# Experts by token lists: each half's tokens sorted by expert, tiles of 128 rows in float32, rows fetched back and added

**Profiler page.** How to read it: one execution, slowest core, us unless ns; L and a number is a source line. 1 busy time by engine, 2 the same in 40 slices (tenths; PEclk the granted TensorE clock), 3 DMA queues, 4 the chain that set the end, 5 groups by cost and what they waited for, 6 DMA issues and landing times. The chain is left out here.

```text
span 1572.4 us, 46810 instructions
## 1 busy us (share of the span) xinstructions
PE 1518.8 (97%) x15504; PEld 1318.1 (84%) x15504; DVE 1103.3 (70%) x3822; ACT 834.5 (53%) x2045; POOL 754.1 (48%) x766
## 2 busy tenths in 40 slices
PE   6899999999999999999899997979999999999998
PEld 5688888888888888888777786858888888888887
DVE  6477777777777777778898883596655555655555
ACT  4676777777777777777577306522333333333332
POOL 2386776767767667677312372232323333232332
PEclk9999999999999999999999998999999999999999
DMA  5411212211111112111000001000000000000003
GB/s 178 124 56 46 57 44 56 56 44 57 48 52 55 45 56 57 44 55 32 3 1 1 2 1 31 11 11 11 11 20 10 10 10 10 11 19 10 0 0 107
DMA packets 38998, 57.03 MB, mean 36 GB/s; under 512 B 5728, under 2 KB 20064, under 8 KB 38944
## 3 DMA queue, kind: packets, MB, share of 16 engines
q1 hardware_dynamic: 37136, 54.88, 12.0%
q10 hardware_dynamic: 1808, 1.45, 0.3%
HBM read 50.02 MB, written 6.29 MB: 36 GB/s over the span
## 5 line engine op out<-in xcount | busy, mean ns | idle before, releaser
L1663 POOL TENSOR_TENSOR ex_h_lo<-ex_h,ex_h_hi 128x512 fp32r<-128x512 f32 x128 | 167.4, 1308 | 383.4 <-ACT ex_h_hi L1595 383.4
L637 ACT ACTIVATE at_prob<-at_prob,at_least 128x257 f32<-128x257 f32 x512 | 257.0, 503 | 140.2 <-DVE at_least L768 140.2
L692 POOL TENSOR_TENSOR at_prob<-at_prob,at_inv 128x514 f32<-128x514 f32 x256 | 264.5, 1044 | 81.9 <-DVE at_inv L776 72.4
L1729 DVE SCALAR_TENSOR_TENSOR g_x_tok<-ex_yp,e_weight,g_x_tok 128x256 f32 (+1 forms) x512 | 212.7, 478 | 105.5 <-PE ex_yp L82 105.3
L686 POOL TENSOR_TENSOR c_ctx_lo<-c_ctx_raw,c_ctx_hi 128x1028 fp32r<-128x1028 f32 x63 | 151.1, 2398 | 123.2 <-ACT c_ctx_hi L629 123.2
L768 DVE CUSTOM_DVE_ANT_0 at_prob<-at_sc,c_mask_add 128x257 f32<-128x257 f32 x512 | 198.9, 422 | 0.0
L1595 ACT ACTIVATE ex_h_hi<-ex_h 128x512 fp32r<-128x512 f32 x128 | 80.9, 632 | 190.5 <-DVE ex_h L1722 190.5
L80 PE MATMUL at_pj<-c_wh,c_ctx_hi 128*128 128x256 f32 x512 | 162.8, 318 | 0.0
L80 PE MATMUL ex_yp<-ex_w_hi,ex_h_hi 128*128 128x256 f32 x544 | 154.9, 285 | 5.2 <-issue 2.7
L81 PE MATMUL ex_yp<-ex_w_hi,ex_h_lo 128*128 128x256 f32 x544 | 154.6, 284 | 0.0
L82 PE MATMUL ex_yp<-ex_w_lo,ex_h_hi 128*128 128x256 f32 x544 | 154.6, 284 | 0.0
(11 more groups left out here) (274 smaller groups left out, 4002.9 us busy)
## 6 DMA issues: line engine op xcount, KB each, us to landing
c_ctx_raw<-in_ctxT SPq DMA_DIRECT2D x64, 514.0 KB, 4.0
e_w_raw<-in_w_exp SPq DMA_DIRECT2D x17, 384.0 KB, 3.1
g_x_tok<-in_x SPq DMA_DIRECT2D x8, 512.0 KB, 10.8
out<-g_x_tok SPq DMA_DIRECT2D x8, 512.0 KB, 2.9
vw<-f_vw_sb SPq DMA_DIRECT2D x32, 64.0 KB, 1.7
at_vw<-vw SPq DMA_DIRECT2D x128, 16.0 KB, 1.6
r_conv<-in_W_in SPq DMA_DIRECT2D x2, 512.0 KB, 4.5
r_w_out<-in_W_out SPq DMA_DIRECT2D x1, 512.0 KB, 4.7
```

Source lines behind the costliest of these rows:

```text
L637: nc.scalar.activation(prob[:, b, g, :], prob[:, b, g, :], ACT.Exp, bias=least[b][:, g:g + 1], scale=-1.0, accum_out=total[b][:, g:g + 1]) ...
L692: nc.gpsimd.tensor_tensor(prob[:, b, 2 * h:2 * h + 2, :], prob[:, b, 2 * h:2 * h + 2, :], inv[b][:, 2 * h:2 * h + 2].unsqueeze(2).to_broad ...
L1663: nc.gpsimd.tensor_tensor(h_lo[slot][:, :], h[ipar][:, :], h_hi[slot][:, :].bitcast(F32), ALU.subtract).then_inc(S["h_lo_ready"], 1)
L1729: last = nc.vector.scalar_tensor_tensor(out=xt, in0=yp[ipar][:, t, :], scalar=c["weight"][:, bass.ds(ti, 1), bass.ds(e, 1)].rearrange("p a ...
```

**Timings so far.**

- median of 3 runs: 1574.84 us (1573.77 to 1576.13)
- profiled execution: 1574.43 us, span 1572.4 us
- mean granted TensorE clock: 0.988
- busy, share of the span: PE, PEld: 97%, 84%
- DVE, ACT, POOL: 70%, 53%, 48%
- transfers: 57.03 MB, mean 36 GB/s

**Reference program.**

```python
x = x + xattn(layernorm(x), ctx_1024, ...)
x = x + recurrence(layernorm(x), ...)
x = x + ffn(layernorm(x), ...)

def ffn(x):                     # x: 4096 x 256
    scores = sigmoid(x @ gate_w.T)                      # 16 experts in 4 groups
    choice = scores + e_bias
    # the 2 groups with the largest sums of their best two, then the best 4 experts of them
    topk_idx = top_k(where(group_mask, choice, 0), 4)
    w = take_along_axis(scores, topk_idx);  w = 2.5 * w / (w.sum(-1) + 1e-20)
    g, u = x @ gate_proj[e].T, x @ up_proj[e].T         # 256 -> 128, for each expert e
    out[e] = (silu(g) * u) @ down_proj[e].T             # 128 -> 256
    y = sum over the 4 chosen e of w * out[e]
    return y + (silu(x @ sg.T) * (x @ su.T)) @ sd.T     # the shared expert
```

**Change tried.** The attention, the recurrence and the experts become one program block, and the shared expert's first steps are placed in the recurrence's last blocks. The shared expert stays as it was in arithmetic. The tokens are taken in two halves of 2,048. For each half VectorE finds the four experts of each token, TensorE counts the tokens of each expert before each token, and from this each token gets four slots in a list that is sorted by expert, with each expert's part rounded up to tiles of 128 rows, 80 tiles per half. GpSimd scatters the normalised rows into the list in device memory by indirect transfers of 128 rows (64 per half). The tiles are loaded in pairs, transposed by TensorE, multiplied in plain float32 by the weights of the tile's expert (all experts' weights lie on chip; the tile's expert comes from a register) and stored. GpSimd then gathers each token's four rows back (64 indirect transfers per half), and VectorE adds them with their weights. The lists in device memory are zeroed during the attention stage, by two transfers of 384 KB in each of its 31 turns.

```diff
 # attention stage, SyncE: zeros to the lists
+    def fill(sp, j):
+        for i in range(HALVES):
+            sp.dma_start(a[f"xd{i}"][bass.ds(j * FILL, FILL), :].rearrange("(t p) d -> p t d", p=P),
+                         c["zeros"].unsqueeze(1).to_broadcast([P, FILL // P, DM])).then_inc(c["fill_done"], 16)
...
 # moe, SyncE: tiles in and out, in pairs
+        def load(p):
+            if p == 0:
+                sp.wait_ge(S["su_ready"], NB)
+            if p % HP == 0:
+                sp.wait_ge(sent[p // HP], HT * TOPK * 16)
+            wait(sp, S["xt_ready"], p - 3)
+            rows = slice(p % HP * 2 * P, (p % HP + 1) * 2 * P)
+            sp.dma_start(xs[p % 4].rearrange("p (t d) -> p t d", t=2),
+                         a[f"xd{p // HP}"][rows, :].rearrange("(t p) d -> p t d", p=P)).then_inc(xs_in[p % 4], 16)
...
+        for p in range(NP):
+            load(p)
+            if p >= 5:
+                store(p - 5)
...
 # moe, TensorE: the shared expert with the counts in it, then the pairs of tiles
+            if b == HALF_AT + 2:
+                pe.wait_ge(S["routed"], SLOTS)
...
+        rows_back(0)
+        for p in range(NP):
+            if p % REGS == 0:
+                offsets(p)
+            if p + 1 < NP:
+                rows_back(p + 1)
+            if p > 1:
+                down(p - 2)
+            if p > 0:
+                hidden_back(p - 1)
+            gate_up(p)
...
+        def gate_up(p):
+            pe.wait_ge(S["xs_ready"], p + 1)
+            wait(pe, S["h_ready"], p - 1)
+            for t in range(2):
+                for ci in range(CH):
+                    n0 = (ci * 2 + t) * P
+                    last = nc.tensor.matmul(gu[p % 2][:, t * DM:(t + 1) * DM], xst[p % 2][:, n0:n0 + P],
+                                            weights[:, bass.ds(at[2 * p + t] + ci * DM, DM)], start=ci == 0,
+                                            stop=ci == CH - 1)
+            last.then_inc(S["g_ready"], 1)
...
 # moe, GpSimd: after the low parts of the shared expert's eight blocks
+        def send(i):
+            pool.wait_ge(S["routed"], 3 * i + SLOTS)
+            pool.wait_ge(S["xn_ready"], (i + 1) * HALF_AT)
+            for t in range(HT):
+                b, k0 = i * HALF_AT + t // TPB, t % TPB * DM
+                for k in range(TOPK):
+                    n = t * TOPK + k
+                    pool.indirect_dma_start(
+                        out=a[f"xd{i}"], out_offset=bass.IndirectOffsetOnAxis(ap=slot_of[i][:, n:n + 1], axis=0),
+                        in_=xn_of(b)[:, k0:k0 + DM], in_offset=None).then_inc(sent[i], 16)
+
+        def fetch(i):
+            pool.wait_ge(sent[1], HT * TOPK * 16)
+            for k in range(4):
+                pool.wait_ge(ys_out[k], USED + (i + 1) * HP // 4 * 16)
+            for t in range(HT):
+                ti = i * HT + t
+                wait(pool, S["x_ready"], ti - 3)
+                for k in range(TOPK):
+                    n = t * TOPK + k
+                    pool.indirect_dma_start(
+                        out=back[ti % 4][:, k * DM:(k + 1) * DM], out_offset=None, in_=a[f"yd{i}"],
+                        in_offset=bass.IndirectOffsetOnAxis(ap=slot_of[i][:, n:n + 1], axis=0)
+                        ).then_inc(back_in[ti % 4], 16)
+
+        pool.wait_ge(c["fill_done"], FILL_DONE)
+        for i in range(HALVES):
+            send(i)
+        for i in range(HALVES):
+            fetch(i)
...
 # moe, VectorE: the lists of a half, then the pairs, and the rows fetched back
+            shared_hidden(b)
+            if b == HALF_AT:
+                choose(0)
+                assign(0)
+        shared_add(NB - 2)
+        shared_add(NB - 1)
+        choose(1)
+        assign(1)
...
+        for p in range(NP):
+            if p > 1:
+                rows_out(p - 2)
+            hidden(p)
+            if p >= HP + 7 and (p - HP - 7) % 2 == 0 and (p - HP - 7) // 2 < HT:
+                combine((p - HP - 7) // 2)
+        rows_out(NP - 2)
+        rows_out(NP - 1)
+        for ti in range(HT, NT):
+            combine(ti)
```

More of the change, by code:

```diff
@@ L14 @@
 F32R = mybir.dt.float32r
+U32, I32 = mybir.dt.uint32, mybir.dt.int32
 ACT = mybir.ActivationFunctionType
@@ L39 @@
 PAIRS = BATCH // 2
+TOPK = 4
+HALVES = 2
+HT = NT // HALVES
+HALF_AT = NB // HALVES
+ST = 80
+WE = 3 * DM
+REGS = 4
+USED = 16
+FILL = 3 * P
+FILL_TURNS = PAIRS // 2 - 1
+FILL_DONE = FILL_TURNS * HALVES * 16
 PK = 2 * KEYS
@@ L101, in sem, with front @@
         return self.ctx.enter_context(self.nc.semaphore(f"{self.tag}_{name}"))
[L105 to L123, removed]
+def front(nc, a, c, mk):
     with ExitStack() as ctx:
@@ L145, in front @@
         vp = m.ps("vp")
-        x_in = [m.sem(f"x_in{n}") for n in range(NB)]
-        w_in = [m.sem(f"w_in{i}") for i in range(3)]
+        x_in = [mk.sem(f"x_in{n}") for n in range(NB)]
+        w_in = [mk.sem(f"w_in{i}") for i in range(3)]
         vw_out = [m.sem(f"vw_out{i}") for i in range(4)]
-        S = {k: m.sem(k) for k in ("mask_in", "last_in", "o_in", "b_in", "ctx_in0", "made", "eps_made", "chain", "stat",
+        S = {k: mk.sem(k) for k in ("mask_in", "last_in")}
+        c["loaded"] = x_in + w_in + [S["mask_in"], S["last_in"]]
+        S |= {k: m.sem(k) for k in ("o_in", "b_in", "ctx_in0", "made", "eps_made", "chain", "stat",
                                    "aggr", "sd_ready", "rstd_ready", "w_high", "w_low", "last_hi_ready", "last_lo_ready",
@@ L471, in load_vw @@
                                  "a p n -> (a p) n")).then_inc(S["vw_in"], 16)
+    def fill(sp, j):
+        for i in range(HALVES):
+            sp.dma_start(a[f"xd{i}"][bass.ds(j * FILL, FILL), :].rearrange("(t p) d -> p t d", p=P),
+                         c["zeros"].unsqueeze(1).to_broadcast([P, FILL // P, DM])).then_inc(c["fill_done"], 16)
     def program_sp(sp):
+        sp.wait_ge(c["zeros_made"], 1)
         with sp.Fori(0, PAIRS // 2 - 1) as j:
@@ L477, in program_sp @@
             load_vw(sp, j)
+            fill(sp, j)
         load_vw(sp, NT - 1)
@@ L721, in program_pool @@
             pool_q(pool, 0, b)
+        pool.memset(c["zeros"], 0.0).then_inc(c["zeros_made"], 1)
         rec["clear"](pool)
@@ L908, with recurrent_early @@
 WG, WD = 2 * CH * P, DM
-def recurrent_early(c, m):
+def recurrent_early(c, keep, m):
+    for name, shape, dt in (("conv0", [P, ECH, BLK], F32), ("gate0", [P, ECH, BLK], F32),
+                            ("wih", [P, CH, 2 * EI], F32R), ("wil", [P, CH, 2 * EI], F32R),
+                            ("ve", [P, NT], F32), ("sd", [P, NT], F32), ("shift", [P, NT], F32),
+                            ("pick", [P, NE], F32), ("warm", [P, 1], F32)):
+        c[name] = keep.right(name, shape, dt)
+    c["zeros"] = c["gate0"][:, 0, 0:DM]
     c["xT"] = [[m.right(f"xT{k}{i}", [P, CH, BLK], F32R) for k in ("h", "l")] for i in range(2)]
@@ L916, in recurrent_early @@
     c["xpad"] = [m.right(f"xpad{i}", [P, BPB, SEQ + TAPS - 1]) for i in range(2)]
-    c["conv0"], c["gate0"] = m.right("conv0", [P, ECH, BLK]), m.right("gate0", [P, ECH, BLK])
     for name, shape, dt in (
             ("A", [P, ECH, 32], F32), ("C_T", [P, EI], F32), ("w_out", [P, ECH, DM], F32),
-            ("cols", [P, 32], F32), ("b_out", [P, DM], F32), ("tap_bias", [P, ECH], F32),
-            ("ve", [P, NT], F32), ("sd", [P, NT], F32),
-            ("wih", [P, CH, 2 * EI], F32R), ("wil", [P, CH, 2 * EI], F32R)):
+            ("cols", [P, 32], F32), ("b_out", [P, DM], F32), ("tap_bias", [P, ECH], F32)):
         c[name] = m.right(name, shape, dt)
@@ L928, in recurrent @@
     xT, xn, xpad, tap_bias = c["xT"], c["xn"], c["xpad"], c["tap_bias"]
+    gate_sb = [c["gate0"]] + [m.sb(f"gate{g}", [P, ECH, BLK]) for g in range(1, NB - 1)]
     conv = [c["conv0"]] + [m.sb(f"conv{g}", [P, ECH, BLK]) for g in range(1, NB)]
-    gate_sb = [c["gate0"]] + [m.sb(f"gate{g}", [P, ECH, BLK]) for g in range(1, NB - 1)]
     gate_last = m.sb("gate_last", [P, BLK])
@@ L1008, in z_product, with program_pe @@
         product(pz[j % 2], ECH + j, g).then_inc(S["z_ready"], 1)
-    def program_pe(pe):
+    def program_pe(pe, ex):
         transposes = lambda n: pe_transposes(pe, n)
@@ L1092, in program_pe @@
             outputs(g)
+            if g == NB - 2:
+                ex["transposes"](pe, 0)
     def weight_part(i):
@@ L1181, in program_act @@
         act.wait_ge(S["padded"], 2)
+        act.wait_ge(c["fill_done"], FILL_DONE)
         act.wait_ge(rest_in, 8 * 16)
@@ L1205, in weight_low, with program_pool @@
                                 ALU.subtract).then_inc(S["w_low"], 1)
-    def program_pool(pool):
+    def program_pool(pool, ex):
         def sums(half):
@@ L1233, in program_pool @@
         sums(1)
+        ex["clear"](pool)
         pool.wait_ge(S["gated"], HB * ECH)
@@ L1272, in tap_products, with program_dve @@
                                 ).then_inc(S["tap_bias_ready"], 1)
-    def program_dve(dve):
+    def program_dve(dve, ex):
         cv = c["cols"]
```

(258 more changed lines are left out.)

728 lines of the change are left out of this document (365 added, 363 removed).

**Forecast.** TensorE was taken to set the time, with 535 us of dense expert blocks removed; 1024 + 83 + 224 + 83 + 8 summed to 1422 us, predicted as 1420 us, range 1340 to 1545, with chance 0.85 of faster.

**Outcome.** Faster: a run takes 6.2% less time than it did.

| | before | after |
|---|---|---|
| median | 1574.3 us (1573.59 to 1576.13, 4 runs) | 1476.7 us (1473.66 to 1477.96, 4 runs) |
| profiled execution, span | 1574.43 us, 1572.4 us | 1475.6 us, 1473.9 us |
| mean granted TensorE clock | 0.988 | 0.93 |
| busy: PE, DVE, POOL | 97%, 70%, 48% | 85%, 65%, 56% |
| transfers | 57.03 MB, mean 36 GB/s | 157.17 MB, mean 107 GB/s |

The ratio of after to before is 0.9381 (95% interval 0.9369 to 0.9393): the change makes the kernel 6.2% faster. 1420 us was forecast; 1476.7 us lies inside the stated range.

The account below looks back on a forecast made before the run.

Parts of the forecast that it names:

- end of the shared expert, with the first half's lists in it: Shared expert stage, which ran from 952 to 1013 us before: with an earlier start and the lists, ending near 1024 us.
- scatters of the first half, to the first tile: After the shared expert's last block: 64 indirect transfers at 1.3 us each, 83 us added to the path.
- 80 pairs of tiles: Routed experts: 2.0 us of TensorE a pair, estimated at 2.8 us with waits on ScalarE and VectorE, 224 us in all.
- gathers of the second half, last sums and stores: After the last tile: 64 gathers at 1.3 us each, 83 us, then 8 us for the last sums and stores.
- The indirect transfers: Scatters and gathers: taken at 1.3 us each, between 0.73 us by bytes and 2.3 us with a full small landing.
- the way to slower that was named: GpSimd's 256 indirect transfers don't overlap, cost 2.3 us each and set the end, 1623 us; slower had chance 0.13.
- The other 128 transfers: Indirect transfers besides the first half's scatters and second half's gathers: claimed to hide behind the tiles.
- The lists: About 95 small VectorE operations per half: about 28 us, of which some 22 us hold up the shared expert.
- The zero fill: Attention stage: expected to hide there, since the transfer engines have room; no time was added for it.

**Why the prediction was right, and which of its terms was mis-sized.**

The main cause of the outcome: the dense experts, 128 blocks of 4.18 us or 535 us of TensorE, became 80 pairs of tiles of 3.25 us, 265 us with TensorE busy throughout, and of those 270 us about 177 were given back: 86 us of scatters before the first tile and 91 us of gathers after the last, in which TensorE has almost nothing to do. From the end of the shared expert to the end of the kernel it was some 559 us (1013 to 1572, with the ranking and the last sums) and is 442 us (1032 to 1474), 117 us less; the shared expert ends 19 us later; that leaves the 98 us measured. Halving either row of 64 transfers took 37.0 and 40.5 us off the kernel, and turning the tiles' float32 products into float32r products, of one instruction each, took 67.4 us off: these are the costs that stand on the path.

The forecast was a sum, and its terms can be held against the trace:

| term | forecast | measured |
|---|---|---|
| end of the shared expert, with the first half's lists in it | 1024 us | 1031.8 us |
| scatters of the first half, to the first tile | 83 us | 85.8 us |
| 80 pairs of tiles | 224 us | 265.4 us |
| gathers of the second half, last sums and stores | 91 us | 90.9 us |
| end | 1422 us | 1473.9 us |

Of the 52 us by which the end was missed, 41 are the tiles and 8 the shared expert with the lists.

- **The tiles: TensorE sets their pace, as was said, but its work was undersized, and the waits added to it do not occur.** It was said that a float32 product of 256 columns costs two transposes of 128, 0.22 us, and a pair 2.0 us of TensorE, with waits on the other engines filling it up to 2.8 us. A product is two instructions of 0.216 us, 0.43 us, so a pair is 3.25 us of TensorE (0.65 us of transposes and 2.59 us of products) and there are no waits to add. Two errors of opposite sign stood in the term: 1.25 us too little work and 0.8 us of waits that do not occur, 0.45 us a pair and some 36 us in all; with some 3 us for the slow first pair that is most of the 41 us missed. That the term came as near as it did is luck, since one error hid most of the other. With products of one instruction the stage fell to 195 us, which shows both that TensorE set its pace and that the second instruction is what was left out.
- **The trace of before could have told.** Its float32 output projection of the recurrence, 32 tiles by 4 products of 256 columns, or 128 products, stands there with 112 + 112 + 16 + 16 = 256 matmul instructions, and sixteen of them in a row took 3.62 us. Counting a group's instructions against the loop in the code would have given two per product and 0.45 us. In the kernel after, a float32 product took 0.43 us in the tiles and a float32r product of 256 columns 0.12 us in the shared expert, which is 3.6 times as long. The Trainium skill says, in "FP8 and Floating Point Precision", section "TensorE Precision Notes", that a true float32 product takes four passes through the array, for the high and low parts of both sides. The 3.6 comes near that. The rows are four groups and a run of sixteen of the kernel before, then two starts of float32r products, 0.12 us apart, of the kernel after:

```profile
L1077 PE MATMUL rec_px<-r_w_out,rec_conv 128*128 128x256 f32 x112 | 28.4, 410 | 0.0
L1077 PE MATMUL rec_pz<-r_w_out,rec_conv 128*128 128x256 f32 x112 | 25.3, 379 | 0.0
L1067 PE MATMUL rec_px<-r_w_out,r_conv 128*128 128x256 f32 x16 | 4.3, 390 | 0.7 <-DVE r_conv L1307 0.7
L1067 PE MATMUL rec_pz<-r_w_out,r_conv 128*128 128x256 f32 x16 | 4.1, 379 | 0.0
...
895.06 3.62 PE L1077 MATMUL rec_pz<-r_w_out,rec_conv 128*128 128x256 f32 x16
```

```profile
1023.81 0.28 PE L92 MATMUL ex_yp<-k_wih 128*128 128x256 f32 x1
1023.93 0.28 PE L93 MATMUL ex_yp<-k_wih,k_wil 128*128 128x256 f32 x1
```

- **The indirect transfers were sized rightly, without a row to size them by.** 1.3 us was taken, between 0.73 us by bytes and 2.3 us with a landing each; that the value chosen between these bounds met the measured one is luck. The step is 1.26 us for scatters and 1.25 us for gathers: 0.95 to 0.96 us in which GpSimd is busy and 0.30 us between two. They overlap although each needs 2.4 to 3.5 us to land, so the way to slower that was named, transfers that don't overlap at 2.3 us each and 1623 us in all, did not come true. The other 128 transfers hid behind the tiles, as forecast: TensorE was busy 264.5 of the tiles' 265.4 us. The Trainium skill, in "DMA: Bandwidth & Descriptors", section "Anatomy of one DMA — SWDGE (gpsimd) path", puts most of the fixed cost of one such transfer into its completion and calls the making of descriptors small. For one transfer the trace agrees that landing is the longer part, 2.4 to 3.5 us against 0.96 us of GpSimd; in a row of transfers the landings overlapped, the issue set the pace, and the completion was paid once at the end.
- **The lists cost more of the path than was thought.** 28 us of VectorE were forecast with 22 us of them holding up the shared expert. They took 29.5 us, and VectorE's next sum for the shared expert stood behind them in its order, so nearly all of it held: from its first low part to its last the shared expert took 45.0 us before (966.4 to 1011.4) and 73.4 us now (956.9 to 1030.3), 28.4 us more. By the same marks it began 9.5 us earlier than before, and it ended 8 us later than forecast.
- **The zero fill was rightly taken to be free.** With 384 KB twice a turn the stage moved 87 GB/s instead of 51 to 53, and the last product with the context in the attention began at 756.9 us instead of 756.3.

**What to carry to other kernels.**

Count a group's instructions against the products in the code before sizing new work by it: a float32 product was two instructions here and its transposes one each, and the products' part of a new stage's estimate doubles with that. A rearrangement that cuts arithmetic by a sort pays for it in the stretches where the rows are carried to and fro with nothing to compute, so size those ends first and look for work to put under them. When one limit goes, read the next one's busy share at the same time: here the transfer engines stood at 0.70, and at 0.91 with the loads on the path once the tiles' products were of one instruction each.

**What the runs showed of the hardware that was not expected.**

- An indirect transfer of 128 rows of 1 KB kept GpSimd busy 0.95 to 0.96 us, scatter or gather, alone or beside the tiles' traffic; the step of the scatters was 1.26 us with the transfer engines 0.29 busy (first half's scatters) and with them 0.80 busy (second half's scatters beside the tiles).
- While the first half's scatters ran and TensorE was busy 4.2 of 82.6 us, its granted clock was 0.54 over the stretch and 0.50 in its last 40 us, the 1.2 GHz level. The first pair of tiles still ran at that level: four transposes took 1.09 us where they later took 0.44, and the eight instructions for gate and up 3.44 us where they later took 1.73, some 3 us in all. The 65 us from the first tile on show 0.95, and the stretch behind them 1.00.
- Tiles of 1 KB rows, loaded and stored beside indirect transfers, moved 296 GB/s over 200 us with the transfer engines 0.91 busy, in the run with products of one instruction; the kernel before never needed more than 178 GB/s in any of its 40 slices.
